# Attention, routing and experts on one core: setup off the root, fills written early, two tails reordered, final stage moved into the experts' block

**Trace summary.** How to read it: one execution, slowest core, us unless ns; L and a number is a source line. 1 busy time by engine, 2 the same in 40 slices (tenths; PEclk the granted TensorE clock), 3 DMA queues, 4 the chain that set the end, 5 groups by cost and what they waited for, 6 DMA issues and landing times. The chain is left out here.

```text
span 1334.9 us, 30068 instructions
## 1 busy us (share of the span) xinstructions
PE 1147.7 (86%) x9450; PEld 966.8 (72%) x9451; DVE 862.4 (65%) x2462; ACT 602.9 (45%) x1195; POOL 244.0 (18%) x219
## 2 busy tenths in 40 slices
PE   3799999898989997773299999999999999999960
PEld 2455566565656565553299999999999999999950
DVE  4655566776767677554466766757586767667537
ACT  4467775766666665431222423323232424233225
POOL 4111111122121313223201111111111111111110
PEclk9799999998999998885599999999999999999985
DMA  3587668788786868836813324151424242241216
GB/s 105 142 200 181 157 161 188 174 192 202 170 211 160 217 154 210 228 115 241 279 40 85 71 39 127 32 127 29 116 33 102 55 99 61 32 127 33 34 19 250
DMA packets 106230, 173.35 MB, mean 130 GB/s; under 512 B 9968, under 2 KB 74224, under 8 KB 102000
## 3 DMA queue, kind: packets, MB, share of 16 engines
q1 hardware_dynamic: 91504, 149.73, 42.9%
q0 software_dynamic: 13440, 17.97, 8.1%
q10 hardware_dynamic: 1152, 4.19, 0.8%
HBM read 112.69 MB, written 59.16 MB: 129 GB/s over the span
## 5 line engine op out<-in xcount | busy, mean ns | idle before, releaser
L1369 PE MATMUL HB<-hx,hi 128*128 128x256 f32 x1152 | 326.4, 283 | 2.3 <-DVE lx L1488 2.3
L1369 PE MATMUL HB<-lx,hi 128*128 128x256 f32 x1152 | 322.6, 280 | 0.0
L1369 PE MATMUL HB<-hx,lo 128*128 128x256 f32 x1152 | 322.6, 280 | 0.0
L839 ACT ACTIVATE probs<-SC 128x1024 f32<-128x1024 f32 (+2 forms) x288 | 252.1, 904 | 145.9 <-PE SC L625 87.4
L1457 ACT ACTIVATE gate_s<-HB 128x256 f32<-128x256 f32 x288 | 107.9, 382 | 347.3 <-PE HB L1369 340.5
L1519 DVE TENSOR_TENSOR prod<-gate_s,HB 128x256 f32<-128x256 f32 x288 | 120.8, 420 | 155.9 <-ACT gate_s L1457 110.5
L1369 PEld LDWEIGHTS HB<-hx,hi 128*128 128x128 f32 x1152 | 219.2, 190 | 2.7 <-DVE lo L1474 2.7
L1369 PEld LDWEIGHTS HB<-lx,hi 128*128 128x128 f32 x1152 | 217.8, 189 | 0.0
L1369 PEld LDWEIGHTS HB<-hx,lo 128*128 128x128 f32 x1152 | 217.5, 189 | 0.0
L1331 POOL DMA_INDIRECT ys<-ysb,dest_u x72 | 113.5, 1577 | 535.2 <-ACT ysb L1441 508.5
L1379 PE MATMUL YB<-hi,hh 128*128 128x256 f32 x576 | 162.3, 282 | 3.6 <-DVE lh L1523 3.1
(11 more groups left out here) (157 smaller groups left out, 1633.4 us busy)
## 6 DMA issues: line engine op xcount, KB each, us to landing
QS<-q_stack SPq DMA_DIRECT2D x64, 512.0 KB, 10.4
KS<-k_stack SPq DMA_DIRECT2D x64, 384.0 KB, 8.5
raw<-in_w SPq DMA_DIRECT2D x96, 256.0 KB, 3.3
q_stack<-hl_q SPq DMA_DIRECT2D x64, 256.0 KB
xg<-xs SPq DMA_DIRECT2D x38, 260.0 KB, 3.0
k_stack<-hl_k SPq DMA_DIRECT2D x32, 256.0 KB
ys<-pads SPq DMA_DIRECT2D x1, 4352.0 KB, 15.6
Hs<-in_x SPq DMA_DIRECT2D x8, 512.0 KB, 9.0
```

The source lines that it names most:

```text
L839: return nc.scalar.activation(spread(probs[:, 0, at:at + 1], dst), spread(SC[c % 2][:, 512 * bank:512 * bank + 1], src), ACT.Exp, scale=SCALE)
L1369: last = mm(out, w[:, a, c], x[:, s, a, :], start=(a == 0 and p == 0), stop=(a == DH - 1 and p == 2))
```

**Timings so far.**

- median of 3 runs: 1329.32 us (1324.15 to 1332.99)
- the profiled execution: 1336.67 us, span 1334.9 us
- busy: PE 1147.7 (86%), DVE 862.4 (65%), ACT 602.9 (45%), POOL 244.0 (18%) us
- PE's granted clock: 0.50 of full speed from 620 to 650 us, 0.84 from 650 to 700 us
- PE busy from 600 to 620, 620 to 650 us: 7.61, 6.05 us
- PE busy from 1260 to 1290, behind 1290 us: 28.27, 0 us

**Task.**

```python
# x: 8 sequences of 512 tokens, 256 wide
h = layernorm(x)
h = h + global_latent_attn(rmsnorm(h, norm1_w))      # causal, 16 heads of 16
h = h + local_gqa_attn(rmsnorm(h, norm2_w))          # causal, window of 64
x1 = x + layernorm(h)
f = layernorm(x1)
topw, sel = top_k(f @ gate_w, 2)                     # 8 experts
comb = one_hot(sel, 8) weighted by softmax(topw), summed over the 2 picks
y = 0
for i in range(8):
    y += comb[:, i] * ((silu(f @ w1[i]) * (f @ w3[i])) @ w2[i])    # F = 1024
out = x1 + layernorm(y)
```

**Modification.** The fills of `QS` and `KS` are cut into pieces that run later, between the steps of the first two halves. The loads of sequences 1 and 2, the zeros of `ys` and the spare tiles go on the SP queue ahead of the `WO` loads. In the tails of sequences 6 and 7 the steps are other ones: the two output products of the last half run at steps 2 and 3, with sequence 6's logits, picks and slots behind them, between the parts of sequence 7's tail. The weights of the two picks are worked out ahead of the wait for the ranks, and the slots have two buffers. Half of the padding goes out on ScalarE's queue, and the waits for padding and x1 move to the experts' block. `combine` is no longer a block: its work stands behind the tiles inside `experts`, with room for all eight sequences. A sequence's read of `ys` there waits until the tile that holds its last rows of the last expert has landed (`due_i`, counted by GpSimd in `landed`). The loop over the optional rounds is written out.

```diff
 ENDING = dict(NARROW, out=(2, 4))
+LAST_OUT = dict(NARROW, out=(2, 3))
...
-    return WIDE if steps(k) == 20 else NARROW if k <= 12 else ENDING
+    return WIDE if steps(k) == 20 else NARROW if k <= 12 else ENDING if k < NK else LAST_OUT
...
     if n == NK:
-        at[14:] = [(n, 3), (n, 4), (n, 4), (n, 4)]
+        at[5:] = [(k, 10), (k, 11), (k, 11), (n, 0), (n, 0), (n, 4), (n, 4), (n, 4), (n, 4), (n, 5), (n, 5), (n, 5),
+                  (n, 6)]
     if k == NK:
-        at = [(k, s) for s in (5, 5, 5, 5, 5, 5, 5, 6, 6, 6, 7, 7, 7, 7, 8, 8, 10, 10)]
+        at = [(k, s) for s in (1, 4, 5, 5, 5, 6, 6, 7, 6, 7, 7, 7, 7, 7, 8, 8, 8, 9)]
...
+    did(v.tensor_scalar(due_n[:, :], A["seen"][:, :], float(MT - 1 - (E - 1) * REG), None, ALU.add))
+    did(v.tensor_scalar(due_n[:, :], due_n[:, :], MT.bit_length() - 1, None, ALU.arith_shift_right))
+    did(v.tensor_copy(due_f[:, :], due_n[:, :]))
+    did(v.tensor_scalar(due_f[:, :], due_f[:, :], ends[:, E - 1:E], nt[:, E - 1:E], ALU.add, ALU.subtract))
+    did(v.tensor_scalar(due_f[:, :], due_f[:, :], 1.0, None, ALU.add))
+    did(v.tensor_copy(A["due_i"][:, :], due_f[:, :]))
...
             sp.dma_start(gate[:, :, :], dram["gate_w"].rearrange("(a p) n -> p a n", p=P)).then_inc(wts_in, 16)
+            load_x(1)
+            load_x(2)
+            sp.wait_ge(pads_set, 3)
+            sp.dma_start(dram["ys"].rearrange("(p m) n -> p m n", p=P), spread(pads[:, 0, 0:1], [[0, (DUMP + MT) // P], [1, D]])
+                         ).then_inc(A["zeroed"], 16)
+            for m in range(SPARE):
+                at = E * REG + m * MT
+                sp.dma_start(dram["xs"][at:at + MT, :].rearrange("(m p) n -> p m n", p=P), pads[:, :, :]
+                             ).then_inc(spare_filled, 16)
...
-            load_x(1)
-            load_x(2)
...
-            sp.wait_ge(pads_set, 3)
-            sp.dma_start(dram["ys"].rearrange("(p m) n -> p m n", p=P), spread(pads[:, 0, 0:1], [[0, (DUMP + MT) // P], [1, D]])
-                         ).then_inc(A["zeroed"], 16)
-            for m in range(SPARE):
-                at = E * REG + m * MT
-                sp.dma_start(dram["xs"][at:at + MT, :].rearrange("(m p) n -> p m n", p=P), pads[:, :, :]
-                             ).then_inc(spare_filled, 16)
             sp.wait_ge(pads_ready, 1)
-
-            for e in range(E):
+            for e in range(0, E, 2):
                 at = sp.value_load(pad_i[0:1, e:e + 1], min_val=0, max_val=ROWS - MT)
                 sp.dma_start(dram["xs"][bass.ds(at, MT), :].rearrange("(m p) n -> p m n", p=P), pads[:, :, :]
                              ).then_inc(pads_filled, 16)
-            sp.wait_ge(x1_out, 16 * B)
-            sp.wait_ge(spare_filled, 16 * SPARE)
             sp.wait_ge(A["table_ready"], 1)
             for q in range(NQ):
                 sp.wait_ge(A["raw_in"][q], 48)
@@ -565,7 +569,6 @@
                     load_quarter(sp, A, dram, sp.value_load(A["expert_i"][0:1, 0:1], min_val=0, max_val=E - 1), q)
                 with sp.Else():
                     sp.sem_inc(A["raw_in"][q], 48)
-            sp.wait_ge(pads_filled, 16 * E)
...
-            for g in range(KVH):
+            def masks(g):
...
+            pool.wait_ge(setup_v, 2)
+            masks(0)
+            masks(1)
...
+                        if k == -2 and t == TT - 1:
+                            pool.wait_ge(h_ready, 2)
+                            masks(2)
+                            masks(3)
...
-                                    dram["xs"], bass.IndirectOffsetOnAxis(ap=slot_u[:, c:c + 1], axis=0),
-                                    Ff[:, b % 2, t, :], None).then_inc(scattered, 16)
+                                    dram["xs"], bass.IndirectOffsetOnAxis(ap=slot_u[:, b % 2, c:c + 1], axis=0),
+                                    Ff[:, b % 2, t, :], None).then_inc(scattered[b % 2], 16)
...
-            act.wait_ge(A["const_in"], 16)
-            for g in range(KVH):
+            def twin_rows(g):
                 row = 64 - 64 * (g % 2)
+                act.wait_ge(A["const_in"], 16)
                 nc.scalar.activation(QS[row:row + 64, g, :].rearrange("p (n i) -> p n i", i=64),
                                      spread(const[row:row + 64, CONST["ident"][0] + row:CONST["ident"][0] + row + 1],
                                             [[0, HPG * S // 64], [1, 64]]), ACT.Copy).then_inc(setup_a, 1)
...
+                        if k < 0:
+                            for g in ((0, 1) if k == -2 else (3,)):
+                                twin_rows(g)
...
+                            if k == -2:
+                                twin_rows(2)
...
                         if b > 1:
-                            act.wait_ge(scattered, 16 * 2 * TT * (b - 1))
+                            act.wait_ge(scattered[b % 2], 16 * 2 * TT * (b // 2))
...
-                        key = ("turn_f", b, 0)
-                        act.wait_ge(*filled(key))
-                        release(nc.scalar.activation(FT[:, 0, :], bank(key)[:, :], ACT.Copy), key)
+                        for f in range(DH if b == B - 2 else 1):
+                            key = ("turn_f", b, f)
+                            act.wait_ge(*filled(key))
+                            release(nc.scalar.activation(FT[:, f, :], bank(key)[:, :], ACT.Copy), key)
...
             for k in HALVES:
                 half(k)
+            nc.scalar.preload_act_table(ACT.Silu)
+            act.wait_ge(pads_ready, 1)
+            for e in range(1, E, 2):
+                at = act.value_load(pad_i[0:1, e:e + 1], min_val=0, max_val=ROWS - MT)
+                act.dma_start(dram["xs"][bass.ds(at, MT), :].rearrange("(m p) n -> p m n", p=P), pads[:, :, :]
+                              ).then_inc(pads_filled, 16)
...
             def tail_4(b):
+                if b == B - 2:
+                    return
...
             def tail_6(b):
+                v.tensor_copy(Ff[:, b % 2, :, TOKEN], token2[:, :])
+                dve.wait_ge(weights_exp, b + 1)
+                ts.did(v.tensor_scalar(den[:, :], expd[:, :], 1.0, None, ALU.add))
+                ts.settle()
+                ts.did(v.reciprocal(Ff[:, b % 2, :, WGT], den[:, :]))
+                ts.settle()
+                ts.did(v.scalar_tensor_tensor(Ff[:, b % 2, :, WGT + 1], expd[:, :], 1.0, Ff[:, b % 2, :, WGT], ALU.subtract, ALU.mult))
                 key = ("ranks", b)
                 pr = bank(key)
                 dve.wait_ge(*filled(key))
...
-                v.tensor_copy(Ff[:, b % 2, :, TOKEN], token2[:, :])
+                dve.wait_ge(*freed(key))
+                v.tensor_copy(A["seen"][:, b:b + 1], base[:, E - 1:E])
                 ts.did(v.tensor_copy(Ff[:, b % 2, :, SECOND], slot_f[:, :, 1]))
-                dve.wait_ge(weights_exp, b + 1)
-                ts.did(v.tensor_scalar(den[:, :], expd[:, :], 1.0, None, ALU.add))
-                ts.settle()
-                ts.did(v.reciprocal(Ff[:, b % 2, :, WGT], den[:, :]))
-                ts.settle()
-                ts.did(v.scalar_tensor_tensor(Ff[:, b % 2, :, WGT + 1], expd[:, :], 1.0, Ff[:, b % 2, :, WGT], ALU.subtract, ALU.mult))
-                if b > 0:
-                    dve.wait_ge(scattered, 16 * 2 * TT * b)
+                if b > 1:
+                    dve.wait_ge(scattered[b % 2], 16 * 2 * TT * (b // 2))
                 ts.settle()
                 ts.did(v.tensor_scalar(token2[:, :], token2[:, :], float(S), None, ALU.add))
-                v.tensor_copy(slot_u[:, :], slot_f[:, :, :].rearrange("p t k -> p (t k)")).then_inc(slots_ready, 1)
+                v.tensor_copy(slot_u[:, b % 2, :], slot_f[:, :, :].rearrange("p t k -> p (t k)")).then_inc(slots_ready, 1)
...
+        z = sb("got", [P, B, TT, D])
+        x1s = sb("x1s", [P, B * TT, D])
...
-            with eng.Fori(SURE, NTILES // UNROLL) as r:
-                live = eng.value_load(live_i[0:1, bass.ds(r * UNROLL, 1)], min_val=0, max_val=1)
+            for r in range(SURE, NTILES // UNROLL):
+                live = eng.value_load(live_i[0:1, r * UNROLL:r * UNROLL + 1], min_val=0, max_val=1)
                 with eng.If(live):
                     for s in range(UNROLL):
...
-            sp.wait_ge(A["scattered"], 16 * 2 * TT * B)
+            sp.wait_ge(A["spare_filled"], 16 * SPARE)
+            for n in range(2):
+                sp.wait_ge(A["scattered"][n], 16 * 2 * TT * (B // 2))
+            sp.wait_ge(A["pads_filled"], 16 * E)
             load_x(0, 0, 0)
             load_x(1, 0, 1)
-            sp.dma_start(A["x1"][:, :, :].rearrange("p (b t) n -> p b (t n)", t=TT),
+            sp.wait_ge(A["x1_out"], 16 * B)
+            sp.dma_start(x1s[:, :, :].rearrange("p (b t) n -> p b (t n)", t=TT),
                          dram["x1"].rearrange("(b p t) n -> p b (t n)", p=P, t=TT)).then_inc(x1_in, 16)
...
+            for b in range(B):
+
+                due = sp.value_load(A["due_i"][0:1, b:b + 1], min_val=1, max_val=NTILES + 1)
+                sp.wait_ge(landed, due)
```

(207 more changed lines are left out.)

**Estimate beforehand.** The prediction took attention and expert-tile pipelines to hold the time, unchanged, with gains in three serial stretches around them: 6 + 13 + 15 = 34 us, so 1329.3 - 34 = 1295 us, range 1283 to 1311.

**Effect.** New time over old: 0.9895, so faster.

The changed kernel took 1316.75 us (median of 7 runs, 1314.80 to 1318.17), the kernel before 1332.49 us in the runs beside it (7 runs, 1324.15 to 1335.55). The ratio is 0.9895, with a 95% interval of 0.9872 to 0.9917: faster by 15.7 us, some 1%. The forecast was 1295 us with a range of 1283 to 1311 us. The profiled execution of the changed kernel took 1315.16 us, its span is 1311.9 us.

What follows compares the result with a forecast made beforehand.

Steps and rivals of the forecast that it cites:

- three serial stretches: Head, between the blocks, and end, where TensorE waits; time taken out there should come off the end, 34 us.
- the step that put the pipeline of expert tiles at no change: Attention and expert tiles hold the time; the change was said to leave both pipelines alone.
- written-out rounds that stall: Optional expert rounds, written out, stall on cold code: some 14 us, counted only in the case for a slower kernel.
- case for a slower kernel: Spare writes and last-tile waits cancel 6 and 15, written-out rounds add some 14: about 1344 us; chance 0.02 slower by over 1%.
- The head: Start of kernel: with the fills moved to later gaps the first root starts about 6 us earlier; 6 us counted.
- the queue: SP queue at the head: four spare writes held it 14.37 us, so no more than 6 us was counted.
- Between the blocks: From attention's tails to the first expert matmul: reordered tails plus padding and weight changes, 13 us in all.
- the 7 for the reordered tails: Sequence 7's chain starts some 4 us earlier; weights ahead of ranks and less mixing with sequence 6 give about 3.
- the 6 for the padding and its waits behind the slots: Of 25.35 us behind the slots, halved padding issue, later landing wait and weight splits under scatters give about 6.
- The end: Final stage: ScalarE's work begins near 1291 instead of 1305.75, and the last two reads arrive in time: about 15 us.

**Why the prediction was wrong.**

The direction was right, and all three serial stretches shrank as forecast. What failed is the step that put the pipeline of expert tiles at no change. 1295 us were forecast, 34 us under the 1329.3 us known then, and 1316.75 us were measured, 15.7 us under the 1332.49 us measured beside it.

**Main cause: the skipped written-out round.** The forecast held that the change leaves the pipeline of expert tiles alone. It does not: the change also writes out the two optional rounds, and the second is not live. TensorE, on its way past this round to the last three steps of the last tile, stood still for 10.31 us with nothing to wait for, and its clock fell to half, so that 18 matmuls took 4.2 us. From the first expert matmul to the last eviction the changed kernel took 640.64 us instead of 628.3, a loss of 12.3 us. With the loop put back alone it took 1305.63 us, and the gap was 0.30 us; with the skipped round left out, and the one before it still written out, it took 1303.10 us without a gap. Both lie inside the forecast range of 1283 to 1311 us, and their runs lie clear of the changed kernel's (1301.30 to 1307.42 against 1314.80 to 1318.17 us). The forecast did name written-out rounds that stall, at some 14 us, but only inside its case for a slower kernel, and put nothing of it into the sum. That the 14 us, for which it gave no row, came near the 12.3 us is luck.

Why the skip stalls is argued, not shown: the likely reason is that the code behind the skip was not there yet when the engine arrived. No semaphore, data or other engine ends the wait. Five instruction packets move in the gap of 10.31 us and four in the gap of 5.78 us that was left with the reads held back, none in the same place with the loop and one with the skipped round left out; the rows don't say which engine a packet served. The Trainium skill ("Runtime: NRT & Kernel Launch", section "Instruction fetch mechanics") says that fetching runs ahead in sequence, and that a taken branch to a target outside the current window has to fetch it before execution goes on. The runs agree with that: a gap at the skip even with idle DMA engines (5.78 us), none where nothing is skipped, and 0.30 us in the loop, whose body had just run, so that the code behind it could be there already. The same section names this as one reason to unroll fully. That is not what was done here: the round was written out but stayed behind a branch, and the skip became dear.

**The early reads.** With all reads of `ys` held behind the last tile, and the rounds still written out, the gap was 5.78 us at a DMA share of 0.03; with seven of the eight reads of 512 KB issued ahead of the last tile's end, at 0.75, it was 10.31. Each is one trace. The reads are still worth having: held back, the kernel took 1324.81 us (one run), and its final stage began 8 us later.

**The head.** Six us were forecast for taking the first root of the normalisation out from behind the fills; 4.3 came. DVE's work behind the root did start 6 us earlier (8.72 against 14.84 us), and the data of the first store of stacked keys were ready 9.9 us earlier (27.50 against 37.42 us). But that store waited for its queue: it was issued at 33.42 us instead of 37.51, behind the spare rows (15.88 us of issue) and the `WO` loads. The forecast named the queue and took nothing off for it.

**Between the blocks.** Thirteen us were forecast, 7.4 came. Of the 7 for the reordered tails, 4.9 came: in the changed kernel the sum x1 of sequence 7 waited 2.38 us for the load of its residual, and the work on sequence 6's slots (606.66 to 608.72 us) stood between sequence 7's statistics and its norm. Of the 6 for the padding and its waits behind the slots, 2.5 came: the eight scatters still take 10 us of GpSimd's issue, and 6.4 us pass from the end of the last issue (630.84 us) to the tile load (637.27), across the end of the block, where 8.7 passed before (644.97 to 653.71).

**The end.** Fifteen us were forecast for the final stage's early start; 17.2 came. ScalarE began it 1.3 us behind its last eviction, with two sequences' statistics done by DVE during TensorE's gap, and DVE waited for none of the reads, not even the eighth, which alone had to wait for the last tile.

With the tile stage unharmed the sum would have been 4.3 + 4.9 + 2.5 + 17.2, or 29 us, close to what the kernel with the loop gained (28.6 us, 1334.23 to 1305.63). The 5 us that still lack to the forecast's 34 are these three terms: head and middle came 7.3 us short, the end 2.2 us over.

**What to carry to other kernels.**

Writing out a loop was free here while the code ran straight through (no gap with the one live round written out); a written-out body of three tiles that got skipped cost TensorE 5.8 us on idle DMA engines and 10.3 on busy ones, where the loop form cost 0.3 with the DMA engines as busy. So look twice before writing out a long body that may be skipped; whether a shorter one would cost less was not tried. In a sum, ask of each part of the change, its side edits too, what it does to the stage called untouched, and look for "issue" ahead of an engine's work: it is idle time that no wait explains.

**What the runs showed that was not expected.**

Behind the gap of 5.78 us, as behind that of 10.31, TensorE's granted clock stood at half (0.50 and 0.52, that is 1.2 of 2.4 GHz), having been full ahead of it: the 18 matmuls there took 4.20 us, against 2.31 us in the kernel with the loop, behind a gap of 0.30 us (1272.51 to 1274.82 us). The price of the stall is therefore 1.9 us above its length. And the stall depended on the data traffic, in the one trace of each: the same skip took 5.78 us with the DMA engines idle and 10.31 us with the early reads under way, though the same traffic made no gap where nothing was skipped (share 0.98).
